# Last segment of a mixture-of-experts kernel: the order of the final sum's terms, and the queue that loads its base

## The chip, the cores and the metric

The kernel runs as one program on 1 core of one Trainium2 chip. The metric is device time in microseconds (us) of that execution. Engines are named as in the profile: PE is TensorE's matmul (PEld its weight loads), DVE is VectorE, ACT is ScalarE, POOL is GpSimd, SP is SyncE. A q behind the name is the engine's instruction queue, where DMAs are issued.

## The reference

Cross attention is followed by a feed-forward part with 32 routed experts and a shared one. Tokens are 8 x 512 = 4096 rows of 1024 float32 values. The change touches the end of the feed-forward part only:

```python
topk_w, topk_ids = lax.top_k(scores, K)                 # K = 4
topk_w = topk_w / jnp.sum(topk_w, axis=-1, keepdims=True)
...
act = jax.nn.silu(g) * u
ys = lax.ragged_dot(act, w2, group_sizes)
...
routed = jnp.sum(y.reshape(T, K, H) * topk_w[..., None].astype(ys.dtype), axis=1)
shared = jax.nn.silu(flat @ sg) * (flat @ su) @ sd
out = residual + (routed + shared).reshape(B, S, H)
...
x = x + jnp.tanh(g_ffn[0]) * _L0_ffn_ref(_layernorm(x, axis=-1), ...)
```

## The kernel before

After attention and ranking, `experts` works through 34 segments (`SEGMENTS`), each with one expert's weights of inner width 512. Segment 0 is the first half of the shared expert over all 32 tiles (`TT`) of 128 tokens, segments 1 to 32 are the routed experts over the tiles of tokens sorted to them, and segment 33 ("last") is the second half of the shared expert over all 32 token tiles. Products are made in three passes, from a high and a low part of both factors (`three_passes`, L113 to L115).

Segment 0 writes `base_rows` (residual plus gated first half of the shared expert). The routed segments write their product tiles to `y_rows` in HBM. The last segment makes the output tile n as the sum of `base` of tile n (512 KB read from `base_rows`), the gated product of the second half of the shared expert in PSUM (`y_ps`), and four rows per token gathered from `y_rows` and weighted (`rows[0..3]`, 512 KB each, in the space of a weight buffer, so the trace calls them `opening_w_hi`). The gathers are indirect DMAs issued by GpSimd (L1422); for each buffer it waits on the count `s_sum` that says that the last sum has read it.

All engines run the same series of steps. In step t:
- the tensor engine makes the first product of tile t (`gu`, 48 matmuls), transposes x of tile t+1, makes the second product of tile t-1 (`y_ps`, 24 matmuls; it waits for `at_lo` of tile t-1 and for `y_ps` to be free, `y_right`), and transposes the activation of tile t;
- ScalarE makes silu, the high part of x, the high part of the activation (`at_hi`), then stores tile t-1 when VectorE has finished it (L1472) and loads `base` (L1475), which the sum of the next step reads;
- VectorE multiplies (L1554), makes the low part of x (L128), then finishes tile t-1 (`finish`: the addition with product and `base` at L1535, four additions of rows at L1544), then makes the low part of the activation (`at_lo`, L128).

`y_out`, `base`, `y_ps` and each row buffer exist once. `finish` therefore also waits for `y_stored`, the landing of the store of the tile before. After step 31 the tensor engine makes the second product of tile 31, VectorE finishes that tile, and ScalarE stores it; that is the end of the kernel.

SP's queue issues only the weight loads (L1346) into a ring of four raw buffers, 12 chunks per segment, each behind a wait for its buffer. Its last one is issued as the last segment begins.

Of the kernel before, what the change touches and what calls it, by code (L numbers as in the profile page):

```python
# [27 lines left out]
ALU = mybir.AluOpType  # L28
# [9 lines left out]
NEXP, TOPK, FF = 32, 4, 512  # L38
# [3 lines left out]
TT = TOKENS // P  # L42
# [27 lines left out]
def carry(eng, ticks):  # L70


    eng.sem_inc(ticks, 1)
# [32 lines left out]
def within(i, n):  # L106

    return not isinstance(i, int) or 0 <= i < n
# [1147 lines left out]
def experts(nc, h_rows, base_rows, y_rows, w1_all, w2_all, table, kept, opening, out):  # L1256
# [6 lines left out]
    with ExitStack() as ctx:  # L1263
        t_ = Tools(nc, ctx, "e")
        ticks = t_.sem("ticks")
# [9 lines left out]
        y_out = t_.sb("y_out", [P, DM], F32)  # L1275
        base = t_.sb("base", [P, DM], F32)
# [7 lines left out]
        rows = [free[:, k, :].bitcast(F32) for k in range(TOPK)]  # L1284
# [3 lines left out]
        y_ps = t_.ps("y_ps", [P, DM])  # L1288
        hv = h_rows.rearrange("(n p) d -> n p d", p=P)
        bv = base_rows.rearrange("(n p) d -> n p d", p=P)  # L1290
# [7 lines left out]
        y_ready, y_left, y_right, y_stored = t_.sem("y_ready"), t_.sem("y_left"), t_.sem("y_right"), t_.sem("y_stored")  # L1298
        base_in = t_.sem("base_in")
        s_table, s_numbers, s_entry, s_scattered = t_.sem("table"), t_.sem("numbers"), t_.sem("entry"), t_.sem("scattered")  # L1300
        s_index, s_sum = t_.sem("index"), t_.sem("sum")
# [36 lines left out]
        with nc.Block() as block:  # L1338
            @block.sync
            def _(sp):  # L1340
# [20 lines left out]
                with sp.Fori(2, SEGMENTS) as e:  # L1361
                    load(e, range(PARTS))

            @block.gpsimd
            def _(pool):
                make_identity(nc, pool, ident, s_id)
# [44 lines left out]
                def gather(n):  # L1411

                    after(pool, rows_in[TOPK - 1], n * 16)
                    carry(pool, ticks)
                    nc.gpsimd.tensor_copy(entry[:, :], kept.slots[:, n, :]).then_inc(s_entry, 1)
                    pool.wait_ge(s_entry, n + (TT + 1))
                    carry(pool, ticks)
                    for k in range(TOPK):
                        if within(n - 1, TT):
                            pool.wait_ge(s_sum, n * (TOPK + 1) + (k + 2 - (TOPK + 1)))  # L1420
                            carry(pool, ticks)
                        pool.indirect_dma_start(out=rows[k], out_offset=None, in_=y_rows,  # L1422
                                                in_offset=bass.IndirectOffsetOnAxis(ap=entry[:, k:k + 1], axis=0))\
                            .then_inc(rows_in[k], 16)
# [15 lines left out]
            def _(act):  # L1440
# [39 lines left out]
                def step(t, e, slot, fresh, kind, before, n):  # L1480
                    act.wait_ge(gu_ready, t + 1)
                    nc.scalar.activation(act_sb[:, :], gu[:, 0, :], ACT.Silu).then_inc(silu_ready, 1)  # L1482
                    if not (kind == "last" and isinstance(n, int) and n == TT - 1):
                        high_of_x(t + 1)
                    if before:
                        left_half(t - 1, before)
                    act.wait_ge(at_ready, t + 1)
                    nc.scalar.copy(at[0][:, :, :], at_ps[:, :, :]).then_inc(a_hi, 1)
                    if before:
                        store(t - 1, before, None if before == "routed" else (TT - 1 if n is None else n - 1))  # L1490
                        if kind != "routed":
                            load_base(n)
                    if fresh:
                        for c in range(KC, PARTS):
                            split(e, slot, c)
                        if not (isinstance(e, int) and e == LAST):
                            for c in range(KC // 2):
                                split(e + 1, 1 - slot, c)
# [13 lines left out]
            def _(dve):  # L1512
# [12 lines left out]
                def finish(t, kind, n):  # L1525


                    dve.wait_ge(y_ready, t + 1)
                    dve.wait_ge(y_stored, t * 16 + 16)
                    carry(dve, ticks)  # L1530
                    if kind == "routed":
                        nc.vector.tensor_copy(y_out[:, HALF:DM], y_ps[:, HALF:DM]).then_inc(y_right, 1)
                        return
                    dve.wait_ge(base_in, (n + 1 + (TT if kind == "last" else 0)) * 16)
                    done = nc.vector.scalar_tensor_tensor(y_out[:, :], y_ps[:, :], kept.gate[:, 1:2], base[:, :],  # L1535
                                                          ALU.mult, ALU.add)
                    if kind == "shared":
                        done.then_inc(y_right, 1)
                        return
                    done.then_inc(s_sum, 1)  # L1540
                    for k in range(TOPK):
                        dve.wait_ge(s_sum, n * (TOPK + 1) + (k + 1))
                        dve.wait_ge(rows_in[k], (n + 1) * 16)
                        done = nc.vector.scalar_tensor_tensor(y_out[:, :], rows[k], kept.weights[:, n, k:k + 1],  # L1544
                                                              y_out[:, :], ALU.mult, ALU.add).then_inc(s_sum, 1)
                    dve.wait_ge(s_sum, (n + 1) * (TOPK + 1))
                    dve.sem_inc(y_right, 1)

# [149 lines left out]
```

## Time and profile before

| | |
|---|---|
| runs, us | 5888.12, 5895.67, 5895.7 |
| median, us | 5895.67 |
| profiled execution, us | 5889.11 |
| its span, first to last instruction, us | 5887.6 |
| mean granted TensorE clock | 0.988 |
| HBM read and written | 595.83 MB, 231.39 MB |

One execution was profiled; its times count from the start of the span. Busy time is not the same as being on the path that sets the end: the rows further down are to be read for what each engine waited for. The page says that ends of matmuls are modelled, so neighbouring matmuls overlap in the listing.

### The profile page before, as it was taken

The page shows a single profiled execution, that of the slowest core. Times are in us where ns is not written, and L with a number is a line of the kernel's source. Part 1 is how long each engine was busy: PE and PEld are TensorE (multiplying, and loading weights), DVE is VectorE, ACT ScalarE, POOL GpSimd, SP SyncE. Part 2 cuts the span into 40 slices and gives each one's busy share as a digit, 9 for nine tenths or more (in the row PEclk, how much of TensorE's full clock was granted, in tenths as well). Part 3 has the DMA queues.
Part 4 walks back from the last instruction along what each step waited for, and adds up shares of the span by engine and source line. Part 5 has one row for each costly group of instructions (what it writes and reads, how often), then busy time and mean ns, then how long its engine had stood idle before and what let it go on. Part 6 is the DMA issues. An engine that isn't in the chain of part 4 may idle for free.

```text
span 5887.6 us, 95266 instructions
## 1 busy us (share of the span) xinstructions
PE 5733.9 (97%) x29977; PEld 4619.5 (78%) x29978; DVE 2984.5 (51%) x5176; ACT 2182.0 (37%) x4142; POOL 1504.6 (26%) x1944
## 2 busy tenths in 40 slices
PE   8999899999999959999999999999999999999998
PEld 7879666666678848888888888888888888888887
DVE  5433899999967762223333333333333333335545
ACT  2222899999922221112333333323233222321110
POOL 0012766666634432221000000000000000002322
PEclk9999999999999979999999999999999999999999
DMA  4345333333344434523444444434344334335655
GB/s 153 133 156 155 96 84 87 81 82 87 76 142 150 156 119 164 182 93 119 147 146 142 146 146 143 143 120 154 118 148 142 114 135 142 132 116 198 212 208 192
DMA packets 319724, 803.68 MB, mean 137 GB/s; under 512 B 68688, under 2 KB 112376, under 8 KB 318816
## 3 DMA queue, kind: packets, MB, share of 16 engines
q1 hardware_dynamic: 196032, 385.56, 21.1%
q0 software_dynamic: 65808, 223.14, 11.4%
q10 hardware_dynamic: 57744, 193.49, 8.6%
q8 instruction: 42, 0.69, 0.0%
q14 instruction: 98, 0.80, 0.0%
HBM read 595.83 MB, written 231.39 MB: 141 GB/s over the span
## 4 chain that ended last, share of the span: by engine, by line
PE 63%; DVE 0%; DMA 0%; ACT 0%; issue 0%; POOL 0%; ACTq 0%; DVEq 0%; POOLq 0%
PE e_gu L115 13%; PE e_gu L113 13%; PE e_gu L114 13%; PE e_y_ps L115 6%; PE e_y_ps L114 6%; PE e_y_ps L113 6%; PE e_xt_ps L1582 3%; PE e_at_ps L1620 2%; DVE e_y_out L1544 0%; DMA e_base<-base_rows 0%; DVE e_y_out L1535 0%; DVE e_xt_lo L128 0%; DVE e_act L1554 0%; ACT e_act L1482 0%; ACT e_xt_hi L1451 0%
## 5 line engine op out<-in xcount | busy, mean ns | idle before, releaser
L1554 DVE TENSOR_TENSOR e_act<-e_act,e_gu 128x512 f32<-128x512 f32 x209 | 143.5, 687 | 1385.1 <-ACT e_act L1482 1385.1
L629 POOL TENSOR_SCALAR a_sm<-a_sm,a_rsum 128x512 f32<-128x512 f32 x1024 | 690.9, 694 | 305.5 <-DVE a_rsum L714 305.4
L651 ACT ACTIVATE a_sm<-a_sm,a_least 128x512 f32<-128x512 f32 x1024 | 737.4, 744 | 21.6 <-issue 20.1
L1482 ACT ACTIVATE e_act<-e_gu 128x512 f32<-128x512 f32 x209 | 124.7, 597 | 1646.2 <-PE e_gu L115 1646.2
L708 DVE CUSTOM_DVE_ANT_0 a_sm<-a_s,first_ms 128x512 f32<-128x512 f32 x1024 | 686.3, 691 | 21.5 <-PE a_s L751 15.7
L113 PE MATMUL e_y_ps<-e_w_hi,e_at_hi 128*128 128x512 f32 x1672 | 669.8, 401 | 7.3 <-DVE e_at_lo L128 7.3
L113 PE MATMUL e_gu<-e_w_hi,e_xt_hi 128*128 128x512 f32 x1712 | 675.8, 395 | 0.0
L115 PE MATMUL e_gu<-e_w_lo,e_xt_hi 128*128 128x512 f32 x1712 | 667.7, 390 | 0.0
L114 PE MATMUL e_gu<-e_w_hi,e_xt_lo 128*128 128x512 f32 x1712 | 667.0, 390 | 0.0
L115 PE MATMUL e_y_ps<-e_w_lo,e_at_hi 128*128 128x512 f32 x1672 | 653.9, 391 | 0.0
L114 PE MATMUL e_y_ps<-e_w_hi,e_at_lo 128*128 128x512 f32 x1672 | 652.7, 390 | 0.0
L113 PE MATMUL e_gu<-opening_w_hi,e_xt_hi 128*128 128x512 f32 x1632 | 645.5, 396 | 1.9 <-DVE e_xt_lo L128 1.9
L115 PE MATMUL e_gu<-opening_w_lo,e_xt_hi 128*128 128x512 f32 x1632 | 637.5, 391 | 0.0
L114 PE MATMUL e_gu<-opening_w_hi,e_xt_lo 128*128 128x512 f32 x1632 | 636.8, 390 | 0.0
L762 PE MATMUL a_tp<-a_ident,a_sm 128*128 128x128 f32 x4096 | 617.8, 273 | 13.4 <-POOL a_sm L629 7.7
L1404 POOL COPY e_index<-e_tokens 128x1 int32 x145 | 36.4, 251 | 2249.8 <-PE e_xt_ps L1582 2249.8
L762 PEld LDWEIGHTS a_tp<-a_ident,a_sm 128*128 128x128 f32 x4096 | 509.8, 140 | 96.1 <-POOL a_sm L629 11.6
L751 PE MATMUL a_s<-first_ks,first_qs 97*128 97x512 f32 x1024 | 501.6, 492 | 7.0 <-POOL a_ident L122 6.2
L115 PEld LDWEIGHTS e_gu<-e_w_lo,e_xt_hi 128*128 128x128 f32 x1712 | 321.3, 188 | 67.7
L114 PEld LDWEIGHTS e_gu<-e_w_hi,e_xt_lo 128*128 128x128 f32 x1712 | 321.8, 188 | 64.0
L751 PEld LDWEIGHTS a_s<-first_ks,first_qs 97*128 97x128 f32 x1024 | 194.8, 190 | 225.4 <-DVE a_least L708 210.4
L113 PEld LDWEIGHTS e_gu<-e_w_hi,e_xt_hi 128*128 128x128 f32 x1712 | 321.6, 188 | 63.6
(214 smaller groups left out, 10309.8 us busy)
## 6 DMA issues: line engine op xcount, KB each, us to landing
opening_raw<-in_w SPq DMA_DIRECT2D x408, 512.0 KB, 4.9
y_rows<-e_y_out ACTq DMA_DIRECT2D x145, 512.0 KB, 2.6
first_qs<-q_parts SPq DMA_DIRECT2D x192, 256.0 KB
q_parts<-first_qs POOLq DMA_DIRECT2D x64, 512.0 KB, 2.9
opening_x<-h_rows POOLq DMA_DIRECT2D x64, 512.0 KB, 5.1
e_base<-base_rows ACTq DMA_DIRECT2D x64, 512.0 KB, 6.4
y_rows<-h_rows SPq DMA_DIRECT2D x48, 512.0 KB, 4.6
q_x_in<-in_x SPq DMA_DIRECT2D x32, 512.0 KB, 3.5
```

Of the source, the lines that this page charges most:

```text
L113: nc.tensor.matmul(out, a[0], b[0], start=first, stop=False)
L114: nc.tensor.matmul(out, a[1], b[0], start=False, stop=False)
L115: return nc.tensor.matmul(out, a[0], b[1], start=False, stop=last)
L629: nc.gpsimd.tensor_scalar(sm[r][:, n, :], sm[r][:, n, :], rsum[:, r, n:n + 1], 1.0, ALU.mult, ALU.mult).then_inc(p_norm, 1)
L651: nc.scalar.activation(sm[r][:, n, :], sm[r][:, n, :], ACT.Exp, bias=least[:, r, n:n + 1], scale=-1.0, accum_out=total[:, r, n:n + 1]).the ...
L708: nc.vector.tensor_tensor_reduce(out=sm[r][:, n, :], in0=s1[BANK[r * ST + n]][:, :], in1=ms[:, n, :], scale=-SCALE, scalar=3.0e38, op0=ALU ...
L751: nc.tensor.matmul(s1[BANK[q]][:, :], qs[slot % 2][:, r, n * P:(n + 1) * P], ks[slot % 2][:, :], start=True, stop=True).then_inc(s1_ready, 1)
L762: done = nc.tensor.transpose(tp[kt // 2][:, kt % 2, n * P:(n + 1) * P], sm[r][:, n, kt * P:(kt + 1) * P], ident[:, :])
L1482: nc.scalar.activation(act_sb[:, :], gu[:, 0, :], ACT.Silu).then_inc(silu_ready, 1)
L1554: nc.vector.tensor_tensor(act_sb[:, :], act_sb[:, :], gu[:, 1, :], ALU.mult).then_inc(act_ready, 1)
L1582: done = nc.tensor.transpose(xt_ps[:, c, :], x[:, c * P:(c + 1) * P], ident[:, :])
L1620: done = nc.tensor.transpose(at_ps[:, c, :], act_sb[:, c * P:(c + 1) * P], ident[:, :])
```

## The change

In the last segment `finish` sums in another order: first `base` plus the first weighted row (into `y_out`), then the other three rows, then, after waiting for the product, the gated product as the last term. The count `s_sum` rises five times per tile as before, but its first count now means that `base` and row 0 have been read, so GpSimd waits for a count lower by one at each row buffer. ScalarE no longer loads `base` in the last segment. SP's queue does it behind its weight loads: tile 0 at once, tile n once the first addition of tile n-1 has been counted. Segment 0 is as before.

```diff
@@ -1361,6 +1361,12 @@
                 with sp.Fori(2, SEGMENTS) as e:
                     load(e, range(PARTS))
 
+                sp.dma_start(base[:, :], bv[0]).then_inc(base_in, 16)
+                with sp.Fori(1, TT) as n:
+                    sp.wait_ge(s_sum, n * (TOPK + 1) + (1 - (TOPK + 1)))
+                    carry(sp, ticks)
+                    sp.dma_start(base[:, :], bv[n]).then_inc(base_in, 16)
+
             @block.gpsimd
             def _(pool):
                 make_identity(nc, pool, ident, s_id)
@@ -1417,7 +1423,7 @@
                     carry(pool, ticks)
                     for k in range(TOPK):
                         if within(n - 1, TT):
-                            pool.wait_ge(s_sum, n * (TOPK + 1) + (k + 2 - (TOPK + 1)))
+                            pool.wait_ge(s_sum, n * (TOPK + 1) + (k + 1 - (TOPK + 1)))
                             carry(pool, ticks)
                         pool.indirect_dma_start(out=rows[k], out_offset=None, in_=y_rows,
                                                 in_offset=bass.IndirectOffsetOnAxis(ap=entry[:, k:k + 1], axis=0))\
@@ -1488,7 +1494,7 @@
                     nc.scalar.copy(at[0][:, :, :], at_ps[:, :, :]).then_inc(a_hi, 1)
                     if before:
                         store(t - 1, before, None if before == "routed" else (TT - 1 if n is None else n - 1))
-                        if kind != "routed":
+                        if kind == "shared":
                             load_base(n)
                     if fresh:
                         for c in range(KC, PARTS):
@@ -1525,24 +1531,31 @@
                 def finish(t, kind, n):
 
 
-                    dve.wait_ge(y_ready, t + 1)
+                    if kind != "last":
+                        dve.wait_ge(y_ready, t + 1)
                     dve.wait_ge(y_stored, t * 16 + 16)
                     carry(dve, ticks)
                     if kind == "routed":
                         nc.vector.tensor_copy(y_out[:, HALF:DM], y_ps[:, HALF:DM]).then_inc(y_right, 1)
                         return
                     dve.wait_ge(base_in, (n + 1 + (TT if kind == "last" else 0)) * 16)
-                    done = nc.vector.scalar_tensor_tensor(y_out[:, :], y_ps[:, :], kept.gate[:, 1:2], base[:, :],
-                                                          ALU.mult, ALU.add)
                     if kind == "shared":
-                        done.then_inc(y_right, 1)
+                        nc.vector.scalar_tensor_tensor(y_out[:, :], y_ps[:, :], kept.gate[:, 1:2], base[:, :],
+                                                       ALU.mult, ALU.add).then_inc(y_right, 1)
                         return
-                    done.then_inc(s_sum, 1)
+                    sum_in = base
                     for k in range(TOPK):
-                        dve.wait_ge(s_sum, n * (TOPK + 1) + (k + 1))
+                        if k:
+                            dve.wait_ge(s_sum, n * (TOPK + 1) + k)
                         dve.wait_ge(rows_in[k], (n + 1) * 16)
-                        done = nc.vector.scalar_tensor_tensor(y_out[:, :], rows[k], kept.weights[:, n, k:k + 1],
-                                                              y_out[:, :], ALU.mult, ALU.add).then_inc(s_sum, 1)
+                        nc.vector.scalar_tensor_tensor(y_out[:, :], rows[k], kept.weights[:, n, k:k + 1],
+                                                       sum_in[:, :], ALU.mult, ALU.add).then_inc(s_sum, 1)
+                        sum_in = y_out
+                    dve.wait_ge(s_sum, n * (TOPK + 1) + TOPK)
+                    dve.wait_ge(y_ready, t + 1)
+                    carry(dve, ticks)
+                    nc.vector.scalar_tensor_tensor(y_out[:, :], y_ps[:, :], kept.gate[:, 1:2], y_out[:, :],
+                                                   ALU.mult, ALU.add).then_inc(s_sum, 1)
                     dve.wait_ge(s_sum, (n + 1) * (TOPK + 1))
                     dve.sem_inc(y_right, 1)
```

## Rows read from the trace of the kernel before

**Rows 1.** The page's head, and busy time by engine (share of the span).

```profile
span 5887.6 us, 95266 instructions
...
PE 5733.9 (97%) x29977; PEld 4619.5 (78%) x29978; DVE 2984.5 (51%) x5176; ACT 2182.0 (37%) x4142; POOL 1504.6 (26%) x1944
```

**Rows 2.** Table by stretch: from:to, length, busy us (x instructions) of PE, PEld, DVE, ACT, POOL, clock, DMA.

```profile
5320.00:5888.00 568.00, 550.27 (x2595) 457.44 (x2593) 285.87 (x284) 65.81 (x122) 168.86 (x188) 0.99 0.58 203
5717.70:5735.40 17.70, 17.70 (x86) 14.75 (x85) 9.01 (x9) 2.15 (x4) 5.37 (x6) 1.00 0.58 209
```

**Rows 3.** Waits, last segment: who waited for whom, us in total, times, longest.

```profile
DVE e_y_out L1535 <- PE e_y_ps L115: 128.8, 31, 4.4
```

**Rows 4.** Timeline, VectorE, one step: start, length, line, operation, [idle before, what ended it].

```profile
5838.93 0.69 DVE L1554 TENSOR_TENSOR e_act<-e_act,e_gu 128x512 f32<-128x512 f32 x1 [3.72 <-ACT e_act L1482]
5839.54 1.28 DVE L128 TENSOR_TENSOR e_xt_lo<-e_xt_ps,e_xt_hi 128x512 fp32r<-128x512 f32 x2
5844.96 1.28 DVE L1535 SCALAR_TENSOR_TENSOR e_y_out<-e_y_ps,kept_gate,e_base 128x1024 f32<-128x1024 f32 x1 [4.14 <-PE e_y_ps L115]
5846.49 5.58 DVE L1544 SCALAR_TENSOR_TENSOR e_y_out<-opening_w_hi,kept_weights,e_y_out 128x1024 f32<-128x1024 f32 x4 [0.24 <-DVE e_y_out L1535]
5852.22 0.69 DVE L128 TENSOR_TENSOR e_at_lo<-e_at_ps,e_at_hi 128x512 fp32r<-128x512 f32 x1 [0.15 <-DVE e_y_out L1544]
```

**Rows 5.** Timeline, tensor engine, last two second products: first and last instructions.

```profile
5855.79 0.39 PE L113 MATMUL e_y_ps<-e_w_hi,e_at_hi 128*128 128x512 f32 x1
...
5869.14 0.79 PE L113 MATMUL e_y_ps<-e_w_hi,e_at_hi 128*128 128x512 f32 x1 [7.31 <-DVE e_at_lo L128]
...
5877.19 0.39 PE L115 MATMUL e_y_ps<-e_w_lo,e_at_hi 128*128 128x512 f32 x1
```

**Rows 6.** Timeline, VectorE, the end (tiles 30 and 31).

```profile
5856.62 0.69 DVE L1554 TENSOR_TENSOR e_act<-e_act,e_gu 128x512 f32<-128x512 f32 x1 [3.71 <-ACT e_act L1482]
5861.68 1.28 DVE L1535 SCALAR_TENSOR_TENSOR e_y_out<-e_y_ps,kept_gate,e_base 128x1024 f32<-128x1024 f32 x1 [4.37 <-PE e_y_ps L115]
5863.00 5.25 DVE L1544 SCALAR_TENSOR_TENSOR e_y_out<-opening_w_hi,kept_weights,e_y_out 128x1024 f32<-128x1024 f32 x4
5868.40 0.69 DVE L128 TENSOR_TENSOR e_at_lo<-e_at_ps,e_at_hi 128x512 fp32r<-128x512 f32 x1 [0.15 <-DVE e_y_out L1544]
5877.93 1.28 DVE L1535 SCALAR_TENSOR_TENSOR e_y_out<-e_y_ps,kept_gate,e_base 128x1024 f32<-128x1024 f32 x1 [8.84 <-DMA e_base<-base_rows]
```

**Rows 7.** Timeline, GpSimd: the segment's first step, and gathers of tile 31.

```profile
5330.19 0.19 POOL L1415 COPY e_entry<-kept_slots 128x4 int32 x1 [2.82 <-DMA opening_w_hi<-y_rows,e_entry]
...
5865.09 1.35 POOL L1422 DMA_INDIRECT opening_w_hi<-y_rows,e_entry  x1 [2.83 <-DVE e_y_out L1544]
...
5869.36 0.94 POOL L1422 DMA_INDIRECT opening_w_hi<-y_rows,e_entry  x1 [0.30 <-issue]
```

**Rows 8.** Timeline, ScalarE, the end: its DMA issues.

```profile
5868.39 0.35 ACTq L1472 DMA_DIRECT2D out<-e_y_out  x1
5868.77 0.46 ACTq L1475 DMA_DIRECT2D e_base<-base_rows  x1
5884.65 0.34 ACTq L1472 DMA_DIRECT2D out<-e_y_out  x1
```

**Rows 9.** DMA issues, store of tile 29 and a gather beside it: count, size, us to landing.

```profile
out<-e_y_out ACTq DMA_DIRECT2D x1, 512.0 KB, 5.8
opening_w_hi<-y_rows,e_entry POOLq DMA_INDIRECT x1, 8.7
```

**Rows 10.** DMA issues at the end: `base` of tile 31 and its fourth gather.

```profile
e_base<-base_rows ACTq DMA_DIRECT2D x1, 512.0 KB, 9.1
opening_w_hi<-y_rows,e_entry POOLq DMA_INDIRECT x1, 9.6
```

**Rows 11.** Landing over all issues: the 32 stores to `out`, then 128 gathers.

```profile
DMA to landing us min/median/max: 2.6/5.7/7.0
...
DMA to landing us min/median/max: 4.5/7.6/9.7
```

## The prediction

> **What bounds the kernel now.** I read the busy times first. The tensor engine is busy for 97% of the span [rows 1], so a change that touches neither its instructions nor its waits gains nothing. The table by stretch narrows it down: over the whole last segment it is busy for 550.27 of 568.00 us, but in one of its inner steps for 17.70 of 17.70 us [rows 2]. So the idle time of this stage is not in the 32 tiles, it is at the end, and one step lasts 17.7 us.
>
> The waits are second. VectorE waits for the expert's product 31 times, 128.8 us in total, and once, at the end, for 8.84 us for the transfer of `base` [rows 3, 6]. The 128.8 us cost nothing: in a step VectorE has what the next product needs (`at_lo`) at 5852.22 + 0.69 = 5852.91 [rows 4], and the tensor engine asks for it at 5855.79 [rows 5], 2.9 us later. The change alters that order in every step, but those waits are not on the path.
>
> The end is. I read the timelines of VectorE, GpSimd and ScalarE there [rows 5 to 8]. In the last step VectorE is free at 5856.62 + 0.69 = 5857.31, idles for the product of tile 30, then does five additions (5861.68 to 5868.25), and only then `at_lo` of tile 31 at 5868.40 [rows 6]. The tensor engine waits 7.31 us for that and then makes the last product until 5877.58 [rows 5]. Meanwhile ScalarE has stored tile 30 at 5868.39 and only behind it loaded `base` for tile 31, at 5868.77 [rows 8]; it lands 9.1 us later [rows 10], VectorE has idled 8.84 us and adds from 5877.93 [rows 6]. Five additions more, and the last store is issued at 5884.65 [rows 8]. That store and what follows are not changed.
>
> **The change part by part: inside the segment.** The number of additions stays five, each over 128x1024, and 1.28 us with the product as with a row [rows 4]. What changes is when four of them may run. In a step the low part of x ends at 5839.54 + 1.28 = 5840.82 [rows 4]. Four row additions take 5.58 us [rows 4], to about 5846.5; the product is complete before that (its addition started at 5844.96 [rows 4]), so the last addition ends near 5848.1 and `at_lo` near 5848.9. The margin ahead of the tensor engine's demand at 5855.79 grows from 2.9 to 6.9 us. It is worth nothing in 31 steps, because the margin was there already: cost and gain zero.
>
> The cover for the early additions has to be named, as they now need their inputs sooner. The first addition of the next step comes 17.7 us on, at 5858.5. The buffers of the rows are freed from 5842.1 on. GpSimd issues the first gather 0.8 us after the addition that freed its buffer (addition ended 5864.29, gather 5865.09 [rows 6, 7]) and the fourth 4.27 us after the first [rows 7]: 5842.9 and 5847.2. With 8.7 us to landing [rows 9] the fourth is there at 5855.9 and wanted at about 5862.7. The store, issued near 5848.2, lands after 5.8 us [rows 9] at 5854.0, wanted at 5858.5. `base`, now issued by SP at about 5842.3, lands by 5851.4 even with the longest time [rows 10]. So all inputs have 4.5 us or more. In the segment's first additions, 29 steps of 17.7 us ahead of 5840.82, that is from 5327.5 on, the fourth row is wanted near 5331.7 and is there by 5330.19, when GpSimd goes on [rows 7]. Nothing waits.
>
> SP's queue carries `base` now. Queued behind its new wait on the first addition are only later `base` loads, as all weights were issued ahead of it; the first of the new loads goes out behind the last weights and is used a step later. ScalarE loses 32 issues, one of which took 0.46 us [rows 8], in time in which it was waiting anyway. GpSimd's waits move to an addition earlier by index, to the same row buffer; behind them are only the later gathers. All of that: zero.
>
> **The end, where it counts.** One addition behind another takes 1.32 us there (5863.00 after 5861.68), so five take 4 x 1.32 + 1.29 = 6.57 us [rows 6].
> - Tile 30: VectorE starts at 5857.36 instead of 5861.68 and has summed at 5863.9 (four rows until 5862.6, the product since 5861.4 at the latest). `at_lo` follows at 5864.05 and ends at 5864.75; before it ended at 5869.09.
> - The tensor engine starts its last product at 5864.8, idle for about 3 us instead of 7.31. At the rate of before (5869.14 to 5877.58 [rows 5], 8.4 us) it ends at 5873.2; at the pace of the steps (24 products from 5855.79 to about 5861.4 [rows 5, 6], 5.6 us) at 5870.4.
> - The store of tile 30 goes out 0.14 us after the sum [rows 6, 8], at 5864.05. VectorE has to wait for it, as `y_out` is one buffer. Its landing is the largest unknown: 2.6 us at the least and 7.0 at the most over 32 stores [rows 11]. I take the 5.8 us of the step before [rows 9], where gathers ran beside it as they will here: 5869.85.
> - The rows of tile 31: first gather at 5858.65 + 0.8 = 5859.45, fourth 4.27 later at 5863.7, landing after 8.7 us [rows 9] at 5872.4. `base` is asked for at 5858.7 and there by 5867.9 even in 9.1 us [rows 10].
> - Sum of tile 31: starts at 5869.95; the fourth row is wanted at 5873.9 and there since 5872.4; the product is wanted at 5875.2 and there since 5873.2 at the latest. End 5869.95 + 6.57 = 5876.5, last store at 5876.65 instead of 5884.65: **8.0 us less**.
>
> So the store's landing takes the place of `base` as the last wait. With 7.0 us instead of 5.8 the gain is 6.8. With 2.6 us the fourth row is next: landed 5872.4, two additions and the issue give 5875.2, gain 9.5. If the fourth row also lands in the least time that the traces have for a gather, 4.5 us [rows 11], it is 5866.75 + 6.57 + 0.14 = 5873.5 and with the slow product about 5874.9: 9.8 to 11.2. Nothing reaches below 6.8 unless the early additions don't happen.
>
> The profiled execution took 5889.11 us, of which the span is 5887.6. The changed one should show a span of 5879.6 and 5881.1 us in all. The timed runs were 5888.12, 5895.67 and 5895.7, so two of three lay 6.6 us above the profiled one, and the median is that upper level: 5895.67 - 8.0 = **5887.7**.
>
> **A rule weighed.** A store of 512 KB took 5.8 us beside gathers, and the landings over all 32 run from 2.6 to 7.0 [rows 9, 11]. The Trainium skill, "DMA: Bandwidth & Descriptors", section "Anatomy of one DMA — SWDGE (gpsimd) path", fits a single transfer as 2.0 us plus its bytes over 436 GB/s. By that an estimate of 3.2 us would hold for store and gathers alike, and the gain would be 10.6 us, 5885.1. The trace bears that out for a lone store and speaks against it where five transfers are in flight.
>
> **Rivals.**
> - *Quick landing*: with other transfers gone by then, store and fourth gather land like lone ones (2.6 and 4.5 us [rows 11]). `base` has left this burst, which is for it; the gathers are still in it, against it. Gain 9.5 to 11.2, by 10.6 us a time of 5885.1.
> - *Only `base` is early*: the early additions don't run ahead of the product because a row or a store holds them. Then tile 30 is summed at 5868.25 as before, the fourth gather goes out at 5869.36 [rows 7], lands 9.6 us later [rows 10] at 5879.0, and two additions end at 5881.6: gain 2.9 us, 5892.8. Against it is the 4.5 us margin above.
> - *Slower, the one `y_out` buffer*: additions, store and landing form a ring, about 5.6 + 1.5 + 0.1 + 5.8 = 13.0 us long against the step's 17.7. It is hidden as long as the store lands within 10.5 us. Beyond that each us goes into 31 steps once the tensor engine's 6.9 us are used up; at 11.5 us it is 31 - 8 = 23 us more, 5919. The longest landing is 7.0 [rows 11].
> - *Nothing moves*: the end is bound by something that the waits don't name: 5895.7.
>
> **How the numbers follow.** The forecast has 0.75, quick landing 0.10, only `base` 0.08, slower 0.03, nothing 0.04. A measurement of this kernel tells about 0.2% from no change, which is 11.8 us. No case reaches that by itself, but the runs of before lie on two levels 7.6 us apart, one in three on the lower. If the changed kernel's median falls there, the forecast reads 5888.1 - 8.0 = 5880.1, more than 0.2% down. That puts one third of the chance on faster: 0.33, within 0.2% 0.63, slower 0.04. The range takes in the forecast on both levels and its neighbours: 5888.1 - 11.2 = 5877 at the low end, and 5893, the case of `base` alone, at the high end.
>
> **What would show it.** In the changed profile: in the timeline of VectorE four row additions directly behind the low part of x in each step, and none or little idle time ahead of the product's; steps still of 17.7 us; the tensor engine's last wait near 3 us instead of 7.31; no wait for `base`; a wait of VectorE of about 5.2 us for the store of tile 30; the last store 3 us from the end. A wait for a row there instead, or a step longer than 17.7 us, would show the steps on landing or on cover wrong. A gain beyond 11 us would mean that something outside the end was bound too.

## The result, and the profile after

The changed kernel took 5883.51 us, median of 22 runs (5880.68 to 5893.01), and the kernel before 5894.1 us over 22 (5886.58 to 5898.28). The ratio is 0.9987, 95% interval 0.9981 to 0.9993, so 4.1 to 11.2 us less, and within 0.2% at its middle. Both kernels' runs lie on two levels some 8 us apart, for a reason that stays open (before, 10 runs average 5887.8 and 12 average 5896.2; after, 15 average 5882.7 and 7 average 5891.4), so that level against level the change is worth 5.1 and 4.8 us, while the medians, whose mix of levels differs, are 10.6 us apart.

The profiled execution, one of the lower level as in the kernel before, took 5881.23 us, with a span of 5879.7 us where 5887.6 was before [rows 1]. The table by stretch, columns as in [rows 2]: a step inside the segment is as full as before.

```profile
5320.00:5880.00 560.00, 546.81 (x2586) 454.79 (x2584) 281.41 (x282) 65.81 (x122) 167.37 (x186) 0.99 0.62 206
5717.70:5735.40 17.70, 17.70 (x85) 14.75 (x85) 8.92 (x10) 2.15 (x4) 5.39 (x7) 1.00 0.60 207
```

The waits of the last segment answer to [rows 3]. VectorE's 128.8 us for the product are gone from its additions (its idle time now lies ahead of L1567, where it waits for ScalarE: 279.8 us where the same wait took 150.4), the tensor engine's one wait is 3.0 us, and `base` is not waited for at all.

```profile
DVE e_act L1567 <- ACT e_act L1488: 279.8, 35, 10.0
...
DVE e_y_out L1551 <- DMA out<-e_y_out: 7.2, 1, 7.2
DVE e_y_out L1557 <- DVE e_y_out L1551: 5.8, 32, 0.2
...
PE e_y_ps L113 <- DVE e_at_lo L128: 3.0, 1, 3.0
```

One step on VectorE, answering to [rows 4]: four row additions (L1551) stand right behind the low part of x, the product's (L1557) 0.18 us behind them, and `at_lo` ends at 5846.46, 7.2 us before the tensor engine asks for it at 5853.64.

```profile
5837.39 1.28 DVE L128 TENSOR_TENSOR e_xt_lo<-e_xt_ps,e_xt_hi 128x512 fp32r<-128x512 f32 x2
5838.59 1.27 DVE L1551 SCALAR_TENSOR_TENSOR e_y_out<-opening_w_hi,kept_weights,e_base 128x1024 f32<-128x1024 f32 x1
5840.01 4.14 DVE L1551 SCALAR_TENSOR_TENSOR e_y_out<-opening_w_hi,kept_weights,e_y_out 128x1024 f32<-128x1024 f32 x3
5844.33 1.28 DVE L1557 SCALAR_TENSOR_TENSOR e_y_out<-e_y_ps,kept_gate,e_y_out 128x1024 f32<-128x1024 f32 x1 [0.18 <-DVE e_y_out L1551]
5845.77 0.69 DVE L128 TENSOR_TENSOR e_at_lo<-e_at_ps,e_at_hi 128x512 fp32r<-128x512 f32 x1 [0.15 <-DVE e_y_out L1557]
```

The end on VectorE, answering to [rows 6]. Tile 30 is summed at 5861.82, and then it waits 7.21 us for the store of that sum, as `y_out` is one buffer.

```profile
5854.47 0.69 DVE L1567 TENSOR_TENSOR e_act<-e_act,e_gu 128x512 f32<-128x512 f32 x1 [8.01 <-ACT e_act L1488]
5855.08 1.28 DVE L1551 SCALAR_TENSOR_TENSOR e_y_out<-opening_w_hi,kept_weights,e_base 128x1024 f32<-128x1024 f32 x1
5856.39 3.93 DVE L1551 SCALAR_TENSOR_TENSOR e_y_out<-opening_w_hi,kept_weights,e_y_out 128x1024 f32<-128x1024 f32 x3
5860.54 1.28 DVE L1557 SCALAR_TENSOR_TENSOR e_y_out<-e_y_ps,kept_gate,e_y_out 128x1024 f32<-128x1024 f32 x1 [0.23 <-DVE e_y_out L1551]
5861.98 0.69 DVE L128 TENSOR_TENSOR e_at_lo<-e_at_ps,e_at_hi 128x512 fp32r<-128x512 f32 x1 [0.15 <-DVE e_y_out L1557]
5869.88 1.28 DVE L1551 SCALAR_TENSOR_TENSOR e_y_out<-opening_w_hi,kept_weights,e_base 128x1024 f32<-128x1024 f32 x1 [7.21 <-DMA out<-e_y_out]
5871.20 3.93 DVE L1551 SCALAR_TENSOR_TENSOR e_y_out<-opening_w_hi,kept_weights,e_y_out 128x1024 f32<-128x1024 f32 x3
5875.31 1.28 DVE L1557 SCALAR_TENSOR_TENSOR e_y_out<-e_y_ps,kept_gate,e_y_out 128x1024 f32<-128x1024 f32 x1 [0.18 <-DVE e_y_out L1551]
```

The tensor engine there, answering to [rows 5], and the clock around its last product (the third number from the end in the table by stretch: 1.00 is 2.4 GHz, 0.50 is 1.2 GHz).

```profile
5853.64 0.39 PE L113 MATMUL e_y_ps<-e_w_hi,e_at_hi 128*128 128x512 f32 x1
...
5862.73 0.79 PE L113 MATMUL e_y_ps<-e_w_hi,e_at_hi 128*128 128x512 f32 x1 [3.04 <-DVE e_at_lo L128]
```

```profile
5863.00:5865.00 2.00, 2.00 (x5) 1.54 (x6) 0.00 (x0) 0.00 (x0) 0.00 (x0) 0.50 0.92 254
5867.00:5869.00 2.00, 2.00 (x10) 1.66 (x9) 0.00 (x0) 0.00 (x0) 0.00 (x0) 1.00 0.43 170
```

The chain that ended last names the store's landing where `base` stood: 7.68 us.

```profile
5861.98 7.68 DMA out<-e_y_out
...
5869.88 1.30 DVE e_y_out L1551
```

From here on **the distance** is the time from the first matmul of tile 30's second product to the issue of the last store. The tensor engine is not idle before that matmul within the segment, so the distance holds all that the change can move at the end. Before it is 5884.65 - 5855.79 = 28.86 us [rows 5, 8]; after, the last store goes out at 5876.75, so 5876.75 - 5853.64 = 23.11 us. The change is worth **5.75 us** there. The other 2.15 us of the spans' difference (5855.79 against 5853.64) arose long before the changed code: the first load of `base` in segment 0, which is the same code in both, was issued at 2161.8 us before and at 2159.7 after. What caused that part stays open.

### The profile page after: what moved, and what is told of

It reads as the page before. It is cut to its first block, busy times and chain, and to the rows that moved or that the text cites. A ratio compares the mean times of both kernels' runs of the same rounds, so it can differ in the third digit from the quotient of the medians.

```text
span 5879.7 us, 95453 instructions
## 1 busy us (share of the span) xinstructions
PE 5730.6 (97%) x29976; PEld 4616.9 (79%) x29978; DVE 2981.6 (51%) x5176; ACT 2182.0 (37%) x4142; POOL 1501.6 (26%) x1944
## 4 chain that ended last, share of the span: by engine, by line
PE 63%; DVE 0%; DMA 0%; ACT 0%; issue 0%; POOL 0%; DVEq 0%; POOLq 0%; ACTq 0%
PE e_gu L115 13%; PE e_gu L113 13%; PE e_gu L114 13%; PE e_y_ps L115 6%; PE e_y_ps L114 6%; PE e_y_ps L113 6%; PE e_xt_ps L1595 3%; PE e_at_ps L1633 2%; DVE e_y_out L1551 0%; DMA out<-e_y_out 0%; DVE e_y_out L1557 0%; DVE e_xt_lo L128 0%; ACT e_act L1488 0%; DVE e_act L1567 0%; ACT e_xt_hi L1457 0%
## 5 line engine op out<-in xcount | busy, mean ns | idle before, releaser
L1567 DVE TENSOR_TENSOR e_act<-e_act,e_gu 128x512 f32<-128x512 f32 x209 | 143.5, 687 | 1514.5 <-ACT e_act L1488 1514.5
```

The source lines that it names most:

```text
L1567: nc.vector.tensor_tensor(act_sb[:, :], act_sb[:, :], gu[:, 1, :], ALU.mult).then_inc(act_ready, 1)
```

## The experiments

The runs of each are compared with the kernel before on the same chip; the distance comes from the profile. The code cuts show the lines that matter, for e1 against the kernel before, for all others against the changed kernel; ... stands for lines left out.

| kernel | distance, us | median, us | of before, us | ratio, 95% interval |
|---|---|---|---|---|
| before | 28.86 | | 5894.1 | |
| changed | 23.11 | 5883.51 | 5894.1 | 0.9987 (0.9981 to 0.9993) |
| e1, base on SP alone | 28.22 | 5888.69 | 5888.89 | 1.0 (0.9991 to 1.001) |
| e2, order alone | 24.94 | 5885.38 | 5888.89 | 0.9993 (0.9984 to 1.0002) |
| e3, rows apart | 22.79 | 5881.08 | 5888.89 | 0.9986 (0.9977 to 0.9995) |
| e7, fourth gather later | 22.55 | 5883.02 | 5888.89 | 0.9989 (0.998 to 0.9999) |
| e4, sum apart | 19.97 | 5880.57 | 5888.65 | 0.9987 (0.9978 to 0.9997) |
| e5, rows and sum apart | 19.26 | 5878.03 | 5888.65 | 0.9976 (0.9967 to 0.9986) |
| e6, no gathers for tile 31 | 19.49 | 5878.96 (one run) | 5888.65 | |
| e8, product apart too | 17.02 | 5877.16 | 5888.65 | 0.9981 (0.9972 to 0.999) |
| e9, all of tile 31 apart | 15.77 | 5875.45 | 5894.73 | 0.9976 (0.9967 to 0.9985) |
| changed, again | 23.04 | 5888.72 | 5894.73 | 0.9991 (0.9982 to 1.0) |

e6 leaves out the routed part of tile 31, so its figures serve only to see what the gathers cost. The whole kernel's times scatter by more than most of these steps, and the rows come from several chips, so what follows is read from the distances, one profile for each kernel. The changed kernel's repeat shows both: distance 23.04, and a median 5 us higher than in the first round because 7 of its 11 runs were on the upper level.

### One part of the change at a time

**e1: base on SP, old order.**

```diff
+                sp.dma_start(base[:, :], bv[0]).then_inc(base_in, 16)
+                with sp.Fori(1, TT) as n:
+                    sp.wait_ge(s_sum, n * (TOPK + 1) + (1 - (TOPK + 1)))
...
-                        if kind != "routed":
+                        if kind == "shared":
                             load_base(n)
```

> The kernel before with one part of the change alone: SP's queue loads base as soon as the first addition has read it, the order of the terms is the old one. Measured from the first matmul of tile 30's second product to the issue of the last store: 28.86 us in the kernel before, 23.11 us in the changed one. Theory A (the waits stand in a row, the product right behind base): in the kernel before the last product ended at 5877.58 and base came at 5877.93, so with base early the additions of tile 31 start when the product is there, and the distance is 28.5 us, a gain of 0.3 us. Theory B (the prediction's figure for base alone, which looked at gathers and left out the product): the last two additions follow the fourth gather and the distance is 26.0 us, a gain of 2.9 us.

The distance was 28.22: 0.64 us less, near theory A's 28.5 and far from theory B's 26.0. In VectorE's timeline the idle time ahead of tile 31's first addition is 8.21 us where it was 8.84 in [rows 6], and now ends with the product:

```profile
5866.19 0.69 DVE L128 TENSOR_TENSOR e_at_lo<-e_at_ps,e_at_hi 128x512 fp32r<-128x512 f32 x1 [0.15 <-DVE e_y_out L1550]
5875.09 1.28 DVE L1541 SCALAR_TENSOR_TENSOR e_y_out<-e_y_ps,kept_gate,e_base 128x1024 f32<-128x1024 f32 x1 [8.21 <-PE e_y_ps L115]
```

**e2: new order, base on ScalarE.**

```diff
-                sp.dma_start(base[:, :], bv[0]).then_inc(base_in, 16)
-                with sp.Fori(1, TT) as n:
...
-                        if kind == "shared":
+                        if kind != "routed":
                             load_base(n)
```

> The changed kernel with base loaded by ScalarE again, right behind the store of the tile before; the order of the terms is the new one. Same distance (23.11 us in the changed kernel). Theory A: base lands 8 to 9.1 us after an issue about 0.4 us behind the store's, so it is the last input of tile 31 by 0.7 to 1.9 us: 23.8 to 25.0 us. Theory B: the store lands just as late with base behind it, base costs nothing: 23.1 us. Either way all but 1 to 2 us of the change's gain should come from the order of the terms.

The distance was 24.94, theory A: the order alone brings 3.92 of the 5.75 us, and `base` is last again.

```profile
5862.31 0.69 DVE L128 TENSOR_TENSOR e_at_lo<-e_at_ps,e_at_hi 128x512 fp32r<-128x512 f32 x1
5872.04 1.28 DVE L1546 SCALAR_TENSOR_TENSOR e_y_out<-opening_w_hi,kept_weights,e_base 128x1024 f32<-128x1024 f32 x1 [9.04 <-DMA e_base<-base_rows]
```

So the two parts cover for each other: `base` on SP brings 0.64 us under the old order and 24.94 - 23.11 = 1.83 under the new one. The store of tile 30 landed later in this run too, 8.5 us behind its issue, but `base` was the last to come.

### What the end waits for now

**e4: the sum of tile 31 in a buffer of its own** (`y_last`, in the trace `opening_raw`).

```diff
+        y_last = opening.raw[:, 0, :]
...
+                    own_y = kind == "last" and isinstance(n, int) and n == TT - 1
+                    target = y_last if own_y else y_out[:, :]
+                    if not own_y:
+                        dve.wait_ge(y_stored, t * 16 + 16)
```

> The changed kernel, and the sum of tile 31 goes to a buffer of its own, so that its additions don't wait for the store of tile 30; the gathers are as in the changed kernel. Distance from the first matmul of tile 30's second product to the issue of the last store, 23.11 us in the changed kernel. Theory A (the store's landing was the last wait, the fourth row is next): its gather goes out 7.8 us behind the first matmul and lands in 9.0 us, two additions and the issue follow: 19.7 us. Theory B (the store's landing only hides something equally late): 22 us or more.

19.97 us, theory A. The store's landing was the last wait and the fourth row the next; in VectorE's timeline the additions now stop for single rows, 2.52 us for the fourth:

```profile
5861.90 1.28 DVE L1556 SCALAR_TENSOR_TENSOR opening_raw<-opening_w_hi,kept_weights,e_base 128x1024 f32<-128x1024 f32 x1
5864.19 1.28 DVE L1556 SCALAR_TENSOR_TENSOR opening_raw<-opening_w_hi,kept_weights,opening_raw 128x1024 f32<-128x1024 f32 x1 [1.00 <-DMA opening_w_hi<-y_rows,e_entry]
5866.02 1.28 DVE L1556 SCALAR_TENSOR_TENSOR opening_raw<-opening_w_hi,kept_weights,opening_raw 128x1024 f32<-128x1024 f32 x1 [0.55 <-DMA opening_w_hi<-y_rows,e_entry]
5869.83 1.29 DVE L1556 SCALAR_TENSOR_TENSOR opening_raw<-opening_w_hi,kept_weights,opening_raw 128x1024 f32<-128x1024 f32 x1 [2.52 <-DMA opening_w_hi<-y_rows,e_entry]
5871.30 1.28 DVE L1562 SCALAR_TENSOR_TENSOR opening_raw<-e_y_ps,kept_gate,opening_raw 128x1024 f32<-128x1024 f32 x1 [0.18 <-DVE opening_raw L1556]
```

### Why the store took 7.7 us

The first thing to look up is the same store in the kernel before. There the store of tile 30 took 7.0 us, the largest value in [rows 11], where tile 29's took 5.8 [rows 9]. Three gathers had been issued ahead of both.

```profile
out<-e_y_out ACTq DMA_DIRECT2D x1, 512.0 KB, 7.0
```

**e3: the rows of tile 31 in four buffers of their own**, gathered without waiting for tile 30's sum.

```diff
+        rows_last = [free[:, TOPK + k, :].bitcast(F32) for k in range(TOPK)]
...
-                        if within(n - 1, TT):
+                        own = isinstance(n, int) and n == TT - 1
+                        if within(n - 1, TT) and not own:
```

> The changed kernel, and the four rows of tile 31 go to four buffers of their own (the unused half of the same free weight buffer), so that they are gathered right behind tile 30's, some 4 us earlier than now, and are out of the way when tile 30 is stored. In the changed kernel that store took 7.7 us to land beside the gathers. Theory A (the gathers ahead of it on the DMA engines hold the store back): it lands in about 2.7 us, the additions of tile 31 start near 2.8 us after the store's issue, the distance falls from 23.11 to about 18.0 us, bound by additions and product together. Theory B (the store is slow for another reason, as its place behind 30 others or the writes to HBM): it still takes over 7 us and the distance stays at 23.1 us.

The store still took 7.4 us to land, the distance fell by 0.32 us only. By the figures that is theory B, but the run didn't clear the way as meant: the fourth gather went out at 5858.67 and landed 8.2 us later, at 5866.9, so gathers were in flight for 5 of the store's 7.4 us.

```profile
5853.94 0.96 POOL L1431 DMA_INDIRECT opening_w_hi<-y_rows,e_entry  x1 [0.81 <-POOL e_entry L1423]
...
5858.67 1.01 POOL L1431 DMA_INDIRECT opening_w_hi<-y_rows,e_entry  x1 [0.30 <-issue]
```

```profile
opening_w_hi<-y_rows,e_entry POOLq DMA_INDIRECT x1, 8.2
```

**e7: the fourth gather behind the store's issue.**

```diff
-                            pool.wait_ge(s_sum, n * (TOPK + 1) + (k + 1 - (TOPK + 1)))
+                            pool.wait_ge(s_sum, n * (TOPK + 1) + ((k + 2 if k == TOPK - 1 else k + 1) - (TOPK + 1)))
```

> The changed kernel, but GpSimd issues the fourth gather of each tile only after the last addition of the tile before, so behind the store's issue instead of 0.6 us ahead of it. In the changed kernel the store's data begin to move 2.2 to 3.8 us after its issue, in the kernel before 1.6 us (tiles 30 and 29). Theory A (a store waits behind what is queued when it is issued): with three gathers ahead and not four its data begin about 1 to 2 us sooner, it lands in 5.7 to 6.3 us instead of 7.7, and the distance falls from 23.11 to 21.1 to 21.7 us. Theory B (it only shares the engines with whatever is in flight until it ends): the same bytes are in flight, landing stays at 7.2 to 7.7 us and the distance at 22.6 to 23.1 us.

For tile 30 the landing was 7.1 us and the distance 22.55, a hair outside theory B's bounds (7.2 and 22.6 us) and far from theory A's (6.3 and 21.7 us at the most). Over the 32 stores the answer is another. The landing (least, median, most) in the changed kernel, then in e7:

```profile
DMA to landing us min/median/max: 2.6/7.2/7.7
```

```profile
DMA to landing us min/median/max: 2.6/5.5/7.1
```

The median falls from 7.2 to 5.5 us, and it was 5.7 in the kernel before [rows 11]. There too three gathers were ahead of the store, as the fourth was issued 0.8 us behind it. So in the steps the store is held by what was queued ahead of it (theory A). In the last step the same move is worth less: tile 30's store took 7.7 and 7.6 us in the two profiles of the changed kernel, with four gathers ahead, and 7.1 in e7, 7.0 in the kernel before and 6.6 in e1, with three. That is 0.5 to 1.1 us. With three ahead, the store of the last step is itself 0.8 to 1.6 us slower than the median of its run (5.5 us in e7, 5.7 before, 5.8 in e1). The data of the store of tile 29 begin to move only in the microsecond from 5849 in the changed kernel, over 3 us after its issue at 5845.91; in the kernel before, for the same tile, it was in that from 5854 after 5852.36.

**e6: no gathers for tile 31.**

```diff
                 gather(TT - 2)
-                gather(TT - 1)
...
-                        dve.wait_ge(rows_in[k], (n + 1) * 16)
+                        if not (isinstance(n, int) and n == TT - 1):
+                            dve.wait_ge(rows_in[k], (n + 1) * 16)
```

> The changed kernel without the four gathers of tile 31: its sum takes the rows of tile 30 again, so the last tile's routed part is left out. Nothing but the store of tile 30 is then in flight while it lands. In the changed kernel it took 7.7 us; its data began to move 2.2 us after the issue and the last few per cent came 2 us behind the rest. Theory A (gathers beside it hold it back): 2.6 to 3.0 us, distance 18.0 us, set by product and additions together. Theory C (the instruction fetch of the last, unrolled step or one slow engine holds the store's last part, whatever is in flight): 5 us or more, distance 20.4 us or more. Run e3, where the gathers had gone out 2.8 us earlier and the landing was still 7.4 us, speaks for C or for gathers that were still in flight.

The store took 4.2 us and the distance was 19.49, between A and C, so both take part. Of the 7.7 us some 3.5 go with the gathers, and 1.6 more than the 2.6 us of the last store, with nothing beside it, have another cause. The DMA view of that stretch shows what it looks like (rate in 40 equal slices of 4.3 us, then the queues: packets, MB):

```profile
GB/s 0 0 0 0 0 0 0 0 381 419 457 419 457 267 419 457 267 457 419 267 39 38 0 38 0 38 0 38 38 0 38 38 0 38 0 0 0 0 0 0
...
q10 hardware_dynamic: 144, 0.52, 30.1%
q8 instruction: 1, 0.02, 1.7%
...
out<-e_y_out ACTq DMA_DIRECT2D x1, 512.0 KB, 4.2
```

The store's data move at some 400 GB/s for 12 slices, 1.3 us, and then for 14 slices, 1.5 us, at 38 or 39 GB/s or not at all: never more than one packet in a slice (4 KB in a slice of 0.1075 us is 38 GB/s). The slow part has nine such slices, and the store's 144 packets over 16 DMA engines are nine each: that is what one DMA engine that starts late looks like. In the same stretch one packet of 0.02 MB of the instruction queue moves. By its share, 1.7% of 16 engines over 4.3 us, it took an estimated 1.2 us. Such a packet is there near the end of every kernel here. In e9 below it moved in the microsecond from 5857, over 4 us ahead of tile 30's store, which had nothing beside it and took 2.6 us. So neither the last step as such nor a permanently slow engine explains the 1.6 us. That the instruction packet holds up this one engine fits both runs, but no run moved the packet alone: it is argued, not shown. What is shown is that 1.6 us remain in e6 with no gather and no `base` in flight.

### A version that beats both

**e5: rows and sum of tile 31 apart**, the edits of e3 and e4 together.

> Both the sum and the four rows of tile 31 in buffers of their own. Theory A (waits in a row; with landing out of the way the product is last): the last matmul stood at 15.8 us after the first of tile 30 in the changed kernel, the addition follows 0.6 us behind, then 1.3 us and the issue: 17.9 us instead of 23.11. Theory B (the rows land later than now because their gathers collide with tile 30's): the fourth row lands near 13.4 to 15 us and the additions still end before the product; the distance is only above 18.5 us if it lands after 16 us.

19.26 us where 17.9 were expected: above the 18.5 us up to which theory B would go without a late row, though no row was late, so neither theory had it. The additions were through at 5868.8; VectorE then waited 2.47 us for the product. The tensor engine's last product ran from 5862.49 to 5871.09, 8.6 us, where the changed kernel's took 7.1 (5862.73 to 5869.85). It started after about 3 us of idle time in both, and the clock came back later here: the granted clock (third number from the end) was still 0.50 up to 5867.5, 5.0 us into the product, where the changed kernel had 1.00 by 5867, 4.3 us into its own.

```profile
5864.50:5867.50 3.00, 3.00 (x9) 2.33 (x8) 2.89 (x4) 0.00 (x0) 0.00 (x0) 0.50 0.34 132
```

One landing is no firm figure either: the store of tile 30 took 6.1 us here and 7.4 in e3, with the same gathers ahead of it. Nothing waited for it here.

```profile
5863.50 1.28 DVE L1560 SCALAR_TENSOR_TENSOR opening_raw<-opening_w_hi,kept_weights,e_base 128x1024 f32<-128x1024 f32 x1 [1.07 <-DMA e_base<-base_rows]
5864.82 3.93 DVE L1560 SCALAR_TENSOR_TENSOR opening_raw<-opening_w_hi,kept_weights,opening_raw 128x1024 f32<-128x1024 f32 x3
5871.23 1.28 DVE L1566 SCALAR_TENSOR_TENSOR opening_raw<-e_y_ps,kept_gate,opening_raw 128x1024 f32<-128x1024 f32 x1 [2.47 <-PE e_y_ps L115]
```

**e8: the product of tile 31 to the two PSUM banks of the first product** (`gu`, free by then), and its `at_lo` ahead of tile 30's last addition.

```diff
+                    if not final:
+                        pe.wait_ge(y_left, t + 1)
+                        pe.wait_ge(y_right, t + 1)
...
+                            dst = gu[:, n, :] if final else y_ps[:, cols]
...
+                    if between:
+                        between()
                     dve.wait_ge(s_sum, n * (TOPK + 1) + TOPK)
                     dve.wait_ge(y_ready, t + 1)
```

> As with sum and rows apart, and in the last step alone the product of tile 31 goes to the two PSUM banks of the first product (free by then), and the low part of its activation is made ahead of tile 30's last addition. The tensor engine then doesn't wait for tile 30's sum: its last idle time should fall from 3.04 us to 1.2 us and its clock stay at 2.4 GHz. Theory A (a wait for VectorE was what idled it): additions one behind another set the end, 15.4 to 16.2 us from the first matmul to the last store's issue, against 17.9 us with only the two buffers apart. Theory B (the clock falls all the same): the product lasts 8.4 us and the distance is 17.9 us as before.

The mechanism of theory A holds: idle for 1.40 us instead of 3.04, granted clock 1.00 before and during the product. The distance was 5872.69 - 5855.67 = 17.02, above the range, as `base` of tile 31 took 7.2 us to land among the earlier gathers and VectorE waited 1.57 us for it.

```profile
5863.12 0.50 PE L113 MATMUL e_gu<-e_w_hi,e_at_hi 128*128 128x512 f32 x1 [1.40 <-DVE e_at_lo L128]
```

```profile
5861.80:5863.10 1.30, 0.00 (x0) 0.00 (x0) 1.28 (x3) 0.54 (x1) 0.04 (x1) 1.00 1.03 384
5863.10:5869.00 5.90, 5.78 (x24) 4.42 (x24) 4.26 (x4) 0.00 (x0) 0.00 (x0) 1.00 0.76 292
```

```profile
5862.98 1.27 DVE L1569 SCALAR_TENSOR_TENSOR e_y_out<-e_y_ps,kept_gate,e_y_out 128x1024 f32<-128x1024 f32 x1
5865.82 1.28 DVE L1560 SCALAR_TENSOR_TENSOR opening_raw<-opening_w_hi,kept_weights,e_base 128x1024 f32<-128x1024 f32 x1 [1.57 <-DMA e_base<-base_rows]
```

**e9: base and the gathers' list of tile 31 apart as well.**

```diff
-                with sp.Fori(1, TT) as n:
+                with sp.Fori(1, TT - 1) as n:
...
+                sp.dma_start(base_last, bv[TT - 1]).then_inc(base_last_in, 16)
...
+                        slots_of = entry_last
```

> As e8, and base and the gathers' list of tile 31 have their own buffers too, so that all five loads of tile 31 go out right behind tile 30's, some 8 us earlier. In e8 the additions of tile 31 waited 1.57 us for base; from the first matmul of tile 30's second product to the last store's issue it took 17.02 us. Theory A (VectorE alone is then the path): row additions of tile 31 run straight behind tile 30's last addition at 8.6 us, five take 6.6 us and the issue 0.2: 15.4 us, and 13.5 us less than the 28.86 us of the kernel before, so about 0.23% of the whole. Theory B (so many loads at once land late, or push tile 29's store beyond the 9 us that it has): a wait of VectorE for a row or for a store appears and the distance stays at 16.5 us or more.

> The changed kernel once more, beside e9, for the times on the same chip. The distance should be 23.1 us again (the landing of tile 30's store 7 to 8 us behind its issue) and the median 0.1 to 0.15% below the kernel before.

15.77 us, near theory A's 15.4; VectorE goes from tile 30 to tile 31 with 0.33 us between them and is the path to the end. That is 13.1 us less than before and 7.3 less than the change. On the same chip and in the same rounds e9 came to 0.9976 of the kernel before (0.9967 to 0.9985), the changed kernel to 0.9991 (0.9982 to 1.0). Its runs of the lower level average 5874.4 us and those of the upper 5883.8, where the changed kernel's average 5882.9 and 5890.2: 8.5 and 6.4 us less. e9 has the shortest distance here; by the ratio of the whole kernel it and e5 (0.9976 too) can't be told apart. The changed kernel's repeat had the distance that was expected, and its median was 0.09% below, at the edge of the 0.1 to 0.15% expected.

```profile
5860.67 0.69 DVE L128 TENSOR_TENSOR e_at_lo<-e_at_ps,e_at_hi 128x512 fp32r<-128x512 f32 x1
5861.28 1.27 DVE L1583 SCALAR_TENSOR_TENSOR e_y_out<-e_y_ps,kept_gate,e_y_out 128x1024 f32<-128x1024 f32 x1
5862.88 5.25 DVE L1574 SCALAR_TENSOR_TENSOR opening_raw<-opening_w_hi,kept_weights,opening_raw 128x1024 f32<-128x1024 f32 x4 [0.33 <-DVE e_y_out L1583]
5868.31 1.28 DVE L1583 SCALAR_TENSOR_TENSOR opening_raw<-e_gu,kept_gate,opening_raw 128x1024 f32<-128x1024 f32 x1 [0.18 <-DVE opening_raw L1574]
```

Tile 30's store there (2.6 us), and the tensor engine's last product with the granted clock at 1.00:

```profile
out<-e_y_out ACTq DMA_DIRECT2D x1, 512.0 KB, 2.6
```

```profile
5861.40:5867.00 5.60, 5.59 (x24) 4.43 (x24) 5.16 (x5) 0.00 (x0) 0.00 (x0) 1.00 0.23 94
```

## Why the prediction was right or wrong

**What bounds the kernel: right.** The steps stayed at 17.70 of 17.70 us, and all that the change did lies behind the last full step. The margins inside the segment held: no addition waited for a row, a store or `base` before tile 31. The margin ahead of `at_lo` was put at 6.9 us and is 7.2.

**The waits in a row: right in kind.** The store's landing took the place of `base`, as forecast, and e4 shows the fourth row to be the next. Tile 30's store went out 5861.98 - 5853.64 = 8.34 us after the first matmul; the prediction had 5864.05 - 5855.79 = 8.26.

**The size of one term: wrong.** The prediction took the landing of tile 30's store at 5.8 us, from the store of tile 29 in the kernel before [rows 9], and put its bounds at 2.6 and 7.0 [rows 11]. It was 7.68 us, and 7.6 in the repeat, outside the bounds. This is the step that failed: the landing was taken from the wrong row, in two ways. First, it was another tile's. Tile 30's own store took 7.0 us in the kernel before, 1.2 more than tile 29's; that stood in the trace at hand, as the largest value in [rows 11], and the sum used it as its upper bound where it should have been the middle. Second, both are stores issued ahead of the fourth gather. The changed order puts the store behind it, and that was in the sum's own numbers (fourth gather at 5863.7, store at 5864.05). In the changed kernel tile 29's store, behind four gathers, took 7.5 us: 1.7 more than before, as in the median that e7 moved. The two don't add up: each alone brings 1.2 or 1.7 us, and both together 1.9. The distance was put at 28.86 - 8.0 = 20.86 and was 23.11: 1.88 of the 2.25 us are the landing, 0.12 and 0.16 the gaps of VectorE behind it and ahead of the last addition, 0.08 the part before. So the gain was **5.75 us where 8.0 were forecast**, and below the 6.8 us that the text gave as the least unless the early additions don't happen. They did happen.

**The span of 5879.6 us: right by coincidence.** It was 5879.7, because 2.15 us went missing ahead of the segment. Who compares two spans and not two distances would have taken the sum for exact.

**The time and the chances.** 5887.7 was forecast and 5883.51 came, within the range of 5877 to 5893, and it is within 0.2% by the ratio. That the time is even below the forecast, though the gain was smaller, is luck: the forecast put both medians on the upper level, and for the changed kernel most runs fell on the lower one. How much of the median is the mix of levels shows in the repeat, 5888.72 us for the same kernel.

**The rivals.** Quick landing is out: the store was slower, not faster. The Trainium skill, "DMA: Bandwidth & Descriptors", section "Anatomy of one DMA — SWDGE (gpsimd) path", has for transfers that GpSimd issues a fit of 2.0 us plus bytes over 436 GB/s, which carried over to this store of ScalarE's gives an estimate of 3.2 us. The last store, alone, took 2.6 us, that of e6 4.2, and beside gathers 7.7, so the estimate is roughly right for the lone store only. The rival of `base` alone had a wrong price: it gave 2.9 us, e1 measured 0.64. It followed the fourth gather, which was not the last input there, and left out that the product of tile 31 ended at 5877.58, 0.35 us ahead of `base` in the kernel before. The slower rival needed a landing over 10.5 us; it came to 7.7 at the most, nearer than thought but not there.

**The clock.** The prediction left open whether the tensor engine's pace would fall after about 3 us of idle time. It did: 0.50 from 5863 to 5865, back to 1.00 by 5867. That cost nothing in the changed kernel, since the product was ready at 5869.85 and wanted at 5875.3; in e5 it was the last wait.

## What to carry to other kernels

Put early what is ready early and let the late term be the last of a sum: that shortens a tail by as many operations as stand behind the late one, and no more than the next wait in line allows. Before pricing it, list what is queued ahead of each transfer in the new order, and read the landing time of the very transfer that will be waited for, not of its neighbour a step earlier; a landing time read from the old order holds only as long as the same transfers are ahead. With a tail of this kind, measure from the last point that both traces share to the end and not the whole span, and give the last tile its own buffers first: what the loops do in their steps need not be changed for it.

## What the runs showed of the hardware that was not expected

- A store of 512 KB took 2.6 us alone at the end, 5.5 to 5.7 us in the median with three gathers queued ahead (e7 and the kernel before), 7.2 with four. In the steps, moving one gather's issue by about a microsecond was worth 1.7 us of landing; for tile 30's store, 0.5 to 1.1 us.
- In e6 the store of tile 30, with no other data transfer in flight, took 4.2 us; most of it had moved after 1.3 us at some 400 GB/s, the rest trickled at 39 GB/s or less for 1.5 us. An instruction packet moved in that stretch. In e9, where that packet moved over 4 us earlier, the same store took 2.6 us.
- After 3 us of idle time the tensor engine's granted clock fell to 0.50 as it did after 7.31, and the time until it was back differed between executions: the last product took 7.1 us in the changed kernel, 8.5 in its repeat and 8.6 in e5. At 1.00 throughout, in e9, it took 5.7 (5861.41 to 5867.15). After 1.40 us of idle time it didn't fall.
